# Normalised rows split in SBUF and turned by DMA, in the preparation of five stages

### What is the reference?

```python
def _layernorm(x, axis=-1, eps=1e-05):
    m = jnp.mean(x, axis=axis, keepdims=True)
    v = jnp.var(x, axis=axis, keepdims=True)
    return (x - m) / jnp.sqrt(v + eps)
...
    x = x + _L0_xattn_ref(_layernorm(x, axis=-1), ctx_4096, L0_xattn_Wq, L0_xattn_Wk, L0_xattn_Wv, L0_xattn_Wo)
    x = x + _L0_attn_ref(_layernorm(x, axis=-1), L0_attn_Wq, L0_attn_bq, L0_attn_Wk, L0_attn_bk, L0_attn_Wv, L0_attn_bv, L0_attn_Wo, L0_attn_bo)
    x = x + _L0_ffn_ref(_layernorm(x, axis=-1), L0_ffn_gate_w, L0_ffn_up_w, L0_ffn_down_w, L0_ffn_fc1_w, L0_ffn_fc2_w, L0_ffn_expert_w, L0_ffn_ln_gamma, L0_ffn_ln_beta)
    x = x + _L1_xattn_ref(_layernorm(x, axis=-1), ctx_4096, L1_xattn_Wq, L1_xattn_Wk, L1_xattn_Wv, L1_xattn_Wo)
    x = x + _L1_attn_ref(_layernorm(x, axis=-1), L1_attn_Wq, L1_attn_Wk, L1_attn_Wv, L1_attn_Wo)
    x = x + _L1_ffn_ref(_layernorm(x, axis=-1), L1_ffn_W, L1_ffn_b)
```

### What was edited?

VectorE's normalised tile is split before it is turned: ScalarE writes the high part and VectorE the low part into a new SBUF buffer xr (four slots, row layout), and one DMA transposition of the 128 x 1024 bfloat16 tile writes the turned tile xt. The store to the scratch follows it, two tiles behind in the queue. TensorE and PSUM have no part in it. The rest of the preparation, weights included, keeps its order.

```diff
+        xr = cv([XT, 2, D], BF16)
...
+        def turned_rows(t0, f):
+            return 16 * (t0["ln_var"] - START) * NT // XT + 16 * (f // XT)
...
 # SyncE
+            def keep(t0, f):
+                sp.wait_ge(xt_in[f % XT], 16 + turned_rows(t0, f))
+                sp.dma_start(scratch[f].rearrange("p s k t -> p (s k t)"),
+                             xt[:, f % XT].rearrange("p s k t -> p (s k t)")).then_inc(xt_out[f % XT], 16)
...
-                        sp.wait_ge(sm["proj_free"], 2 + t0["proj_full"] + f + 1)
-                        sp.dma_start(scratch[f].rearrange("p s k t -> p (s k t)"),
-                                     xt[:, f % XT].rearrange("p s k t -> p (s k t)")).then_inc(xt_out[f % XT], 16)
+                        sp.wait_ge(sm["xr_lo"], t0["xr_lo"] + f + 1)
+                        sp.wait_ge(xt_out[f % XT], 16 + turned_rows(t0, f))
+                        sp.dma_start(xt[:, f % XT].rearrange("p s k t -> p (s k) t"),
+                                     xr[:, f % XT].rearrange("p s m -> p (s m)"), transpose=True).then_inc(xt_in[f % XT], 16)
+                        if f >= 2:
+                            keep(t0, f - 2)
+                for f in (NT - 2, NT - 1):
+                    keep(t0, f)
...
 # ScalarE
-                        act.wait_ge(sm["proj_full"], t0["proj_full"] + f + 1)
-
-                        act.wait_ge(xt_out[f % XT], 16 + 16 * (t0["ln_var"] - START) * NT // XT + 16 * (f // XT))
-                        act.activation(xt[:, f % XT, HI], bank[f % 2][:, :].rearrange("p (k t) -> p k t", k=KC), ACT.Copy).then_inc(sm["proj_hi"], 1)
+                        act.wait_ge(sm["ln_xn"], t0["ln_xn"] + f + 1)
+                        if turned_rows(t0, f):
+                            act.wait_ge(xt_in[f % XT], turned_rows(t0, f))
+                        act.activation(xr[:, f % XT, HI], xn[:, f % PREP_T, :], ACT.Copy).then_inc(sm["xr_hi"], 1)
...
 # VectorE
+                        if f >= PREP_T:
+                            dve.wait_ge(sm["xr_lo"], t0["xr_lo"] + f - PREP_T + 1)
...
-                        dve.wait_ge(sm["proj_hi"], t0["proj_full"] + f + 1)
-                        dve.tensor_tensor(xt[:, f % XT, LO], bank[f % 2][:, :].rearrange("p (k t) -> p k t", k=KC),
-                                          xt[:, f % XT, HI], ALU.subtract).then_inc(sm["proj_free"], 1)
+                        dve.wait_ge(sm["xr_hi"], t0["xr_hi"] + f + 1)
+                        dve.tensor_tensor(xr[:, f % XT, LO], xn[:, f % PREP_T, :], xr[:, f % XT, HI], ALU.subtract).then_inc(sm["xr_lo"], 1)
...
 # TensorE
-            def prep(t0, c):
-                for f in range(NT):
-                    pe.wait_ge(sm["ln_xn"], t0["ln_xn"] + f + 1)
-                    pe.wait_ge(sm["proj_free"], t0["proj_full"] + f + 1)
-                    for k in range(KC):
-                        mm = pe.transpose(bank[f % 2][:, k * P:(k + 1) * P], xn[:, f % PREP_T, k * P:(k + 1) * P], identf[:, :])
-                    mm.then_inc(sm["proj_full"], 1)
```

More of the change, by code:

```diff
@@ L170, in build @@
         cv = Carve()
-        cv.at = ARENA - XT * 2 * KC * P
+        cv.at = ARENA - 2 * XT * 2 * KC * P
         xt = cv([XT, 2, KC, P], BF16)
+        xr = cv([XT, 2, D], BF16)
         cv = Carve()
@@ L233, in build @@
         yb, gl = cv([2, D], F32), cv([2, D], F32)
-        names = ("ident_set ident_ok const_ok x_out ln_stat ln_mv ln_var ln_rstd ln_xn w_hi w_free ctx_hi "
+        names = ("xr_hi xr_lo ident_set ident_ok const_ok x_out ln_stat ln_mv ln_var ln_rstd ln_xn w_hi w_free ctx_hi "
                  "ctx_ok proj_full proj_hi proj_free s_full nmax nbias_ok exp_ok rinv_ok p_ok t_full t_hi "
@@ L246, in build @@
         ctx_in = [sem("ctx_in0"), sem("ctx_in1")]
+        xt_in = [sem(f"xt_in{n}") for n in range(XT)]
         xt_out = [sem(f"xt_out{n}") for n in range(XT)]
@@ L269, in build @@
                 c = (X0, A0, F0, X1, A1)[n]
-                block_of("prep", c, ln_stat=NT if n in OWN_STATS else 0, ln_mv=1, ln_var=1, ln_rstd=1, ln_xn=NT, proj_full=NT, proj_hi=NT,
-                         proj_free=NT, w_hi=len(c.chunks), w_free=len(c.chunks))
+                block_of("prep", c, ln_stat=NT if n in OWN_STATS else 0, ln_mv=1, ln_var=1, ln_rstd=1, ln_xn=NT, xr_hi=NT, xr_lo=NT, w_hi=len(c.chunks), w_free=len(c.chunks))
             if n in (0, 3):
@@ L1612, in _ @@
             for kind, t0, c in plan:
-                if kind == "prep":
-                    prep(t0, c)
-                elif kind == "ffn1":
+                if kind == "ffn1":
                     ffn1(t0)
-                else:
+                elif kind != "prep":
                     {"cross": cross, "self": self_, "ffn0": ffn0}[kind](t0, c)
```

### What does the profiler show before the change?

How to read it: one execution, slowest core, us unless ns; L and a number is a source line. 1 busy time by engine, 2 the same in 40 slices (tenths; PEclk the granted TensorE clock), 3 DMA queues, 4 the chain that set the end, 5 groups by cost and what they waited for, 6 DMA issues and landing times.

```text
span 3466.0 us, 74573 instructions
## 1 busy us (share of the span) xinstructions
PE 2940.7 (85%) x28948; PEld 2144.5 (62%) x29170; DVE 1809.4 (52%) x3307; ACT 1527.4 (44%) x3726; POOL 1094.7 (32%) x1059
## 2 busy tenths in 40 slices
PE   3999999999578859966999899989998999756764
PEld 2787878788355536645777577757776677434431
DVE  4444554455567753344444444444444544557777
ACT  2554555555344432214444444444444544334435
POOL 1333333332144413442222222222222222215454
PEclk9999999999689969987999999999999999968876
DMA  4222222221334350104111211121111110023332
GB/s 170 73 72 75 70 68 72 78 74 49 86 63 82 68 155 19 42 3 143 37 36 61 68 37 36 61 68 37 37 61 56 37 40 30 12 71 81 69 65 79
DMA packets 238048, 220.45 MB, mean 64 GB/s; under 512 B 146692, under 2 KB 154756, under 8 KB 237832
## 3 DMA queue, kind: packets, MB, share of 16 engines
q1 hardware_dynamic: 237832, 217.29, 22.0%
HBM read 158.54 MB, written 25.17 MB: 53 GB/s over the span
## 4 chain that ended last, share of the span: by engine, by line
PE 67%; issue 10%; DVE 10%; ACT 5%; POOL 5%; DMA 2%; SPq 0%; DVEq 0%; ACTq 0%; POOLq 0%
PE bank L1347 60%; PE bank L1431 2%; PE bank L1432 2%; POOL arena L817 2%; DVE arena L1116 1%; POOL arena L821 1%; PE bank L1363 1%; ACT arena L912 1%; DVE arena L346 1%; DMA xn_scratch<-arena 1%; DVE arena L1201 1%; POOL rstd L773 1%; DVE arena L1085 1%; DVE arena L1122 1%; DMA xg<-xn_scratch 1%
## 5 line engine op out<-in xcount | busy, mean ns | idle before, releaser
L1347 PE MATMUL bank<-arena 128*128 128x512 bf16 (+7 forms) x10739 | 1557.4, 300 | 139.0 <-DVE arena L1116 60.9
L1347 PEld LDWEIGHTS bank<-arena 128*128 128x128 bf16 (+2 forms) x10944 | 918.0, 102 | 688.9 <-issue 151.4
L1347 PE MATMUL bank<-xg,arena 128*128 128x256 bf16 (+1 forms) x7584 | 907.3, 277 | 72.3 <-DMA xg<-xn_scratch 38.0
L1347 PEld LDWEIGHTS bank<-xg,arena 128*128 128x128 bf16 (+1 forms) x7584 | 772.6, 106 | 182.4 <-issue 70.6
L1100 DVE TENSOR_TENSOR arena<-bank,arena 128x512 bf16<-128x512 f32 (+2 forms) x448 | 268.7, 600 | 469.6 <-ACT arena L899 469.6
L899 ACT ACTIVATE arena<-bank 128x512 bf16<-128x512 f32 (+2 forms) x448 | 235.4, 525 | 564.3 <-PE bank L1347 564.3
L782 POOL TENSOR_TENSOR arena<-arena 128x512 bf16<-128x512 f32 x256 | 302.8, 1185 | 511.1 <-ACT arena L893 511.1
L790 POOL TENSOR_TENSOR arena<-arena 128x384 f32<-128x384 f32 (+1 forms) x256 | 293.6, 1147 | 485.1 <-DVE arena L1110 485.1
L903 ACT ACTIVATE arena<-bank,arena 128x192 f32<-128x192 f32 x768 | 312.9, 417 | 82.2 <-POOL arena L786 79.7
L1128 DVE TENSOR_TENSOR X<-bank,X 128x512 f32 (+1 forms) x128 | 88.6, 692 | 330.1 <-PE bank L1347 330.1
L786 POOL TENSOR_TENSOR arena<-arena,scales 128x2 f32<-128x2 f32 (+1 forms) x256 | 51.1, 200 | 646.6 <-DVE arena L1104 646.4
(11 more groups left out here) (141 smaller groups left out, 2883.7 us busy)
## 6 DMA issues: line engine op xcount, KB each, us to landing
arena<-in_ctxT SPq DMA_DIRECT2D x64, 1024.0 KB, 7.0
xg<-xn_scratch SPq DMA_DIRECT2D x176, 256.0 KB, 2.8
xn_scratch<-arena SPq DMA_DIRECT2D x80, 256.0 KB, 2.1
wstage<-in_L_xattn_Wq SPq DMA_DIRECT2D x8, 1024.0 KB
wstage<-in_L_xattn_Wo SPq DMA_DIRECT2D x8, 1024.0 KB
X<-in_x SPq DMA_DIRECT2D x4, 1024.0 KB, 9.1
out_x<-X SPq DMA_DIRECT2D x16, 256.0 KB, 2.0
wstage<-in_L_xattn_Wq SPq DMA_DIRECT2D x4, 768.0 KB
```

The source lines that it names most:

```text
L1347: mm = pe.matmul(ps, stat(s), mov(m), start=first and n == 0, stop=last and n == 2, skip_group_check=True)
```

### How fast was the old version?

| | before |
|---|---|
| time, median of 3 runs | 3461.28 us (3458.65 to 3464.27) |
| the profiled execution, its own time | 3467.86 us |
| its span | 3466.0 us |
| PE busy | 2940.7 us (85%) |
| DVE busy | 1809.4 us (52%) |
| ACT busy | 1527.4 us (44%) |
| TensorE transpositions of the preparations, L1363 | 320, busy 84.8 us |
| share of L1363 in the chain that ended last | 1% |
| share of the stores to the scratch in that chain | 1% |
| preparation stores, issue to landing | 2.1 us median of 80 |

### What did the forecast say?

The prediction took VectorE to nearly bound the preparation loop, with a serial tail before any product could start. To 3461 us it added 11 us for tails and 15 us for queue and DMA load: 3487 us, range 3458 to 3525 us.

### Did it help?

The kernel now needs 1.9% more time.

The change made the kernel slower: 3525.75 us (median, 3520.51 to 3531.53) against 3460.52 us (median of four runs, one more than in the table above; 3458.65 to 3464.27), a ratio of 1.0188 with a 95% interval of 1.0169 to 1.0206. The profiled execution took 3524.18 us, its span is 3522.4 us.

A forecast was written before the change was run, and what follows sets the result against it.

The forecast's parts named there:

- put at 25 to 35 us each: Length of each of the five preparations before the change, claimed as about 25 to 35 us.
- The tail: Each preparation's serial end: transposition landing adds 3.3 us, TensorE hop removes 1.1 us; 2.2 us longer, 11 us for five.
- The pace: In the preparations' loops, sixteen more issues on SyncE's queue and busy DMA engines cost 3 us per preparation, 15 us in all.
- The bounds of 1.0 to 2.2 us for a tile on the queue: SyncE's queue in the preparations: claimed 1.0 to 2.2 us per tile, against about 1.7 us per tile before.
- Inside the loop little comes back: Preparation loop: removing TensorE's hop gains little, as VectorE, busy 32.00 of 40.00 us, keeps its passes and weight splits.
- The strongest way to the other side: Preparations: TensorE hops bound the loop, transpositions hide, each ends about 3 us earlier, 3446 us; chance of faster 0.13.
- TensorE's idleness: Second and fourth preparations: TensorE's clock is already 0.50, so its idleness there costs nothing new.

### Why was the prediction wrong?

The forecast was slower, by 26 us to 3487 us, with an upper bound of 3525 us; the kernel took 3525.75 us, 65 us more than before. The direction and the place were right; one term of the sum was far too small, and one statement was wrong. The preparations were also put at 25 to 35 us each, and before the change they took 32.6 to 41.5 us.

**The main cause.** Each preparation now sends every tile through the DMA engines twice, from one SyncE queue, and that sets a pace of 2.0 us per tile, and of 2.4 to 2.5 us where weight or bias loads lie between. With the transposition left out and the split tile stored unturned the kernel took 3436.06 us, so transposition and second hop cost 89.7 us, while all that went with TensorE's part was worth 27 us. With a plain copy of the same bytes in the transposition's place it took 3484.75 us, so 49 us belong to the second hop as such and 41 us to turning instead of copying. Two limits hold the pace at once. One is SyncE: with half the bytes in the stores the DMA engines were no longer full (share 0.91), and in the steady stretch transpositions and stores went out without a gap, 1.95 us per tile against 2.01 us (the kernel took 3512.34 us). The other is the DMA engines: with the stores on ScalarE's queue SyncE had only transpositions to issue, and their mean distance stayed at 1.96 us at a share of 1.14 (3533.98 us, with longer tails). With both loosened it fell to 1.76 us, and the kernel took 3513.82 us, 20 us less than with the stores on ScalarE's queue alone. From the first to the last transposition the four later preparations together were 8 us shorter with half the bytes, 4 us with the other queue and 18 us with both. A ring of eight slots instead of four changed nothing (3524.65 us).

**The tail, a transposition's landing of 3.3 us more and a TensorE hop of 1.1 us less, 2.2 us per preparation and 11 us for five: right.** The last transposition of the second preparation landed after 3.11 us, with the store behind it. In the last preparation it was 3.26 us. In four preparations the way from the last tile's issue to the stage's first load grew from 2.2 to between 5.3 and 5.5 us; in the feed-forward's, where a store had landed late before, only from 5.0 to 5.8 us. The TensorE hop fell away at the first tile rather than at the last. Start and tail together cost 9.6 us for the five.

**The pace, sixteen more issues and busier DMA engines put at 3 us per preparation, 15 us in all: this step failed.** Before the change the five preparations took 117.4 us from the first tile's store to the last tile's, 1.57 us per tile. After it they took 170.3 us from the first transposition to the last, 2.27 us per tile. That is 52.9 us, 10.6 us per preparation. The bounds of 1.0 to 2.2 us for a tile on the queue held in the first and the last preparation, with 2.0 us (1.29 us for the transposition's issue, 0.57 us for the store's, which had been 0.33 us, and short gaps), and not in the other three, with 2.4 to 2.5 us. Two things were missed. First, the pace before was taken as 1.7 us, about a whole preparation divided by sixteen, which holds the start as well. In the last preparation it was 1.48 us per tile before and 1.96 us after, 7.2 us together; the tail takes 3.3 us more there and the start 0.9 us less, which makes the 9.6 us measured. Secondly, I saw the DMA share of 0.52 to 0.61 and did not add to it. Sixteen transpositions at about 1.25 us of full DMA are 20 us of the 41.5 us of the second preparation, which leaves no room beside a share of 0.52; after the change the share was 0.89 there. With weight or bias loads ahead in the queue an issue of a transposition can take far longer than its usual 1.3 us: the longest one took 1.3 us in the two preparations that grew by 9.4 and 9.6 us, and 2.6, 3.9 and 4.2 us in the three that grew by 14.0 to 15.3 us. How much of these preparations' further 5 us each is due to that was not measured by a run of its own.

**"Inside the loop little comes back": wrong.** VectorE was called close to its own limit because it was busy 32 of 40 us. But the hops stood in the chain of waits: before the change TensorE's transpositions held 38 us of it in the five preparations, 8.7 of the 35.6 us in the last one, where the forecast took off only 1.1 us at the last tile of each. With neither TensorE nor a transposition a tile of the last preparation took 1.06 us in the chain, all VectorE, and 1.19 us with the weight splits, against 1.48 us before, and the kernel was 27 us faster than before. The strongest way to the other side, that the hops bound the loop more than VectorE and transpositions hide behind it, had the right mechanism in its first half. Its other half did not come about: the transpositions bounded the loop instead.

**TensorE's idleness, said to cost nothing new: right.** The granted clock in the second and fourth preparations is 0.50 of full speed (1.2 GHz) before and after, although TensorE no longer works there, and in each stage between the preparations its mean differs by at most 0.002. The run without the transposition has the same idleness and is faster.

The Trainium skill, DMA: Bandwidth & Descriptors, Rules for kernel authors, says that spreading DMAs over the issuing engines brings no bandwidth, since they share the same sixteen DMA engines, and saves only issue time. The run with the stores on ScalarE's queue agrees: 2.0 us per tile, as with all of them on SyncE's.

The Trainium skill, Advanced Engine Details and Errata, X-Bar Transpose (TRN2), holds transposing DMAs to be as fast as regular ones. The measurement differs, and it decides: with the plain copy in the transposition's place the kernel took 3484.75 us instead of 3525.75 us, and the rate in the trace drops to some 210 GB/s where transpositions run, from some 400 GB/s.

### What carries over to other kernels?

Before a step moves from a compute engine to the DMA, add its time to both budgets of that stretch: the issue time on the one queue that sends everything in order, and the busy share of the DMA engines. When both sums come near the time of the stretch, relieving either alone gains little. And read a loop's pace from the same point of its first and its last pass, not from the length of the stage around it.

### What did the runs show of the hardware?

- SyncE's issue of a 128 x 1024 bfloat16 transposition takes about 1.24 us at least, against 0.47 us for a plain copy of the same 256 KB; with the DMA engines fuller it is 1.29 us, and behind a 1 MB load up to 4.2 us. With the stores in a second queue its median is 1.75 us. So an issue time seems to hold waiting for the DMA engines too, above a floor of its own.
- The issue of a 256 KB store takes 0.33 us when stores follow each other (332 ns median with the transposition left out) and 0.57 us when each stands between two transpositions or copies. With half the bytes it is 0.57 us as well, so the surplus is not one of bytes.
- With the stores in a second queue the DMA engines moved 243 GB/s at a share of 1.14, over 28 us of the last preparation, where one queue moved 247 GB/s at 1.08 over as long a stretch. Two queues side by side moved no more, and each transfer landed later (transpositions 5.0 us instead of 3.2 us).
